# A fused graph and mixture-of-experts network on eight cores: the first group's x in two transfers, its x1 in two banks, signals per block, and a new order beside the expert steps

## The chip, the cores and the metric

The kernel runs as one program on all 8 cores of one Trainium2 chip (two dies of four cores). Each core takes 8 of the 64 graphs; no core talks to another. The metric is the device time of the slowest core, in microseconds, median of 3 runs.

## The reference

There are 64 graphs of 128 nodes with 128 features, fp32. Each goes through four residual layers:

```python
x = x + _L0_gnn_ref(_layernorm(x, axis=-1), adj, ...)   # ((1+eps)*x + adj@x) @ W1 + b1, relu, @ W2 + b2
x = x + _L0_ffn_ref(_layernorm(x, axis=-1), ...)        # 8 experts 128->256->128, gelu, top 2 of a linear gate
x = x + _L1_gnn_ref(_layernorm(x, axis=-1), adj, ...)   # five node groups among the first 25 nodes, two normalised graph convolutions
x = x + _L1_ffn_ref(_layernorm(x, axis=-1), ...)        # 8 experts 128->128->128, gelu, top 2, softmax weights
```

All eight experts are computed for every node and the two chosen are picked by a mask (layer 0) or by weights (layer 1).

## The kernel before

It is written in raw Bass: every engine has its own in-order stream of instructions and waits on semaphores by hand. The 8 graphs of a core are 4 groups of 2 (`SIZE = 2`). In brackets, below and in the text on the time, stands the group: stats0(1) is the layernorm statistics of group 1.

**The main loop.** `STEPS` lists 56 expert steps: 32 of the first layer's FFN (kind 0, 4 groups by 8 experts), 16 of the second on nodes that the graph layer leaves alone (kind 1), and 8 on the remaining rows (kind 2). In step i PE computes z (`z_mm`, three fp32r matmuls for each half, because weights and input are split into a high and a low part), ScalarE takes the gelu into `hid`, PE computes y two steps later (`y_mm`, `LAG = 2`), and VectorE adds y times the weight into x2 (`acc`). z has 2 PSUM banks, y has 3 (`y[0..2]`), and pa, pb, pc serve everything else.

**The work beside it.** Everything else is a set of small steps placed beside the main loop: `PE_PLACES`, `ACT_PLACES`, `DVE_PLACES` and `POOL_PLACES` hold (step, group, i, part), and `run_beside` issues them at that place. i = -1 is the prologue, before the first z. The tables alone set the order of each engine; a wait in one of these steps holds back all that is behind it on that engine.

**The prologue** of a group is: x lands; VectorE takes mean and variance (stats0: `bn_stats` L625, `bn_aggr` L628, variance plus eps L630); GpSimd takes the power -1/2 (L517); VectorE normalises (norm0, L636) and adds (1+eps) times the identity to the adjacency (eye, L646); PE aggregates (agg0, L889); ScalarE copies; PE multiplies by W1 (hid0, L896); ScalarE applies relu (L430); PE computes x1 = b2 (a matmul of ones with the bias row, L908) + hid W2 (L915); VectorE adds x (L664); then stats1, norm1, the transposes xt0 (PE L928), a high part on ScalarE (xt_hi) and a low part on VectorE (xt_lo, L671). The first z needs xt_hi(0) and the first low part of the expert weights (split(0), VectorE L788); its third matmul, L854, needs xt_lo(0). Two groups go through most of this before step 0, the other two beside the steps.

Between these steps PE runs `warm` matmuls on a tile of zeroes (46 in all, `WARM`), which compute nothing that is used. SyncE issues nearly all loads one after the other (`load_group`: x, then adj of a group), then weights in pieces of 256 KB, and b2_diag, the experts' second bias laid out as a diagonal, which ScalarE splits in step `b2` (a copy of 96x1024, line 408; profile name b_part<-b_diag).

Of the kernel before, what the change touches and what calls it, by code (L numbers as in the profile page):

```python
# [1162 lines left out]
```

## Time and profile before

| | us |
|---|---|
| median of 3 runs (lowest, highest) | 123.07 (122.88, 123.18) |
| the profiled execution, its own time | 123.78 |
| its span, slowest core (core 3) | 122.0 |
| spans of the other cores | 120.6 to 121.4 |

The profiled execution's time is 1.78 us above the longest span; that part lies around the first and the last instruction. It is 0.71 us slower than the median of the timed runs. On core 3 PE is busy for 115.7 us, 95% of the span, VectorE 77%, ScalarE 49%, GpSimd 15%. The granted TensorE clock is 1.0 on core 3 and between 0.997 and 1.0 on all cores. DMA is busy in the first 20 us (6.8 MB read) and nearly idle after. A busy PE in this profile is one with a matmul in flight, the warm matmuls among them.

### The profile page before, as it was taken

The page shows a single profiled execution, that of the slowest core. Times are in us where ns is not written, and L with a number is a line of the kernel's source. Part 1 is how long each engine was busy: PE and PEld are TensorE (multiplying, and loading weights), DVE is VectorE, ACT ScalarE, POOL GpSimd, SP SyncE. Part 2 cuts the span into 40 slices and gives each one's busy share as a digit, 9 for nine tenths or more (in the row PEclk, how much of TensorE's full clock was granted, in tenths as well). Part 3 has the DMA queues.
Part 4 walks back from the last instruction along what each step waited for, and adds up shares of the span by engine and source line. Part 5 has one row for each costly group of instructions (what it writes and reads, how often), then busy time and mean ns, then how long its engine had stood idle before and what let it go on. Part 6 is the DMA issues. An engine that isn't in the chain of part 4 may idle for free.

```text
span 122.0 us, 2668 instructions; the slowest of 8 cores (120.6 to 122.0 us)
## 1 busy us (share of the span) xinstructions
PE 115.7 (95%) x896; PEld 108.8 (89%) x896; DVE 93.5 (77%) x385; ACT 59.7 (49%) x132; POOL 18.7 (15%) x32
## 2 busy tenths in 40 slices
PE   6989995999999999999999999999999999999981
PEld 4667895899999989999999999999899999999970
DVE  0775987689777856969954648999979879998892
ACT  4233457937486553565554845654560251354530
POOL 4322200081230000202000005101330200312000
PEclk9999999999999999999999999999999999999999
DMA  4689999930000000000000000000000000100201
GB/s 107 169 253 285 284 267 418 307 143 2 0 8 0 8 17 0 5 0 11 0 5 0 0 13 13 0 5 7 4 0 8 0 0 10 55 0 0 68 5 43
DMA packets 4953, 7.68 MB, mean 63 GB/s; under 512 B 596, under 2 KB 3052, under 8 KB 4812
## 3 DMA queue, kind: packets, MB, share of 16 engines
q1 hardware_dynamic: 4792, 7.42, 20.1%
q8 instruction: 7, 0.11, 0.4%
q10 hardware_dynamic: 148, 0.10, 0.3%
q14 instruction: 6, 0.05, 0.2%
HBM read 6.79 MB, written 0.52 MB: 60 GB/s over the span
## 4 chain that ended last, share of the span: by engine, by line
PE 73%; DMA 8%; DVE 6%; SPq 6%; issue 2%; ACT 1%; DVEq 0%
PE y L876 32%; PE z L850 9%; DMA b_diag<-in_b_diag 8%; PE z L854 8%; PE z L851 8%; DVE out_r L582 2%; SPq L357 2%; PE pa L999 2%; SPq L354 2%; DVE out_c L582 2%; SPq L353 1%; PE pb L990 1%; PE pa L990 1%; PE pa L915 1%; PE pb L915 1%
## 5 line engine op out<-in xcount | busy, mean ns | idle before, releaser
L417 ACT ACTIVATE hid<-z,tiny 128x256 f32<-128x256 f32 (+1 forms) x88 | 42.8, 492 | 33.6 <-PE z L854 33.3
L876 PE MATMUL y<-stage,hid 128*128 128x128 f32 x384 | 58.4, 276 | 0.5 <-DVE out_c L582 0.3
L876 PEld LDWEIGHTS y<-stage,hid 128*128 128x128 f32 x384 | 51.5, 191 | 1.8 <-issue 1.1
L850 PE MATMUL z<-xt_hi,w_hi 128*128 128x256 f32 (+1 forms) x88 | 33.0, 375 | 1.2 <-ACT hid L417 1.2
L854 PE MATMUL z<-xt_lo,w_hi 128*128 128x256 f32 (+1 forms) x88 | 25.8, 293 | 0.0
L851 PE MATMUL z<-xt_hi,w_lo 128*128 128x256 f32 (+1 forms) x88 | 25.7, 292 | 0.0
L517 POOL TENSOR_TENSOR rstd<-var_eps,pow_half 128x2 f32<-128x2 f32 (+2 forms) x13 | 9.9, 763 | 77.1 <-DVE var_eps L630 77.1
L582 DVE SCALAR_TENSOR_TENSOR x<-y,weights,x 128x128 f32<-128x128 f32 x58 | 17.8, 345 | 3.3 <-PE y L876 2.3
L850 PEld LDWEIGHTS z<-xt_hi,w_hi 128*128 128x128 f32 x88 | 16.9, 192 | 1.7 <-issue 1.4
L851 PEld LDWEIGHTS z<-xt_hi,w_lo 128*128 128x128 f32 x88 | 16.9, 192 | 0.0
L854 PEld LDWEIGHTS z<-xt_lo,w_hi 128*128 128x128 f32 x88 | 16.6, 189 | 0.0
L582 DVE SCALAR_TENSOR_TENSOR out_r<-y,weights,out_r 128x128 f32<-128x128 f32 x48 | 13.7, 343 | 0.3
L1033 PE MATMUL y<-warm 128*128 128x256 bf16 x46 | 8.4, 350 | 1.1 <-DVE warm L820 1.1
L1033 PEld LDWEIGHTS y<-warm 128*128 128x128 bf16 x46 | 5.5, 124 | 2.7 <-DVE warm L820 1.1
L582 DVE SCALAR_TENSOR_TENSOR out_c<-y,weights,out_c 128x128 f32<-128x128 f32 x16 | 4.4, 345 | 0.3 <-PE y L876 0.2
L788 DVE TENSOR_TENSOR w_lo<-stage,w_hi 128x512 fp32r<-128x512 f32 x6 | 4.1, 685 | 0.0
L671 DVE TENSOR_TENSOR xt_lo<-pc,xt_hi 128x384 fp32r<-128x384 f32 (+1 forms) x3 | 1.5, 510 | 3.2 <-ACT xt_hi L408 3.2
L408 ACT ACTIVATE w_hi<-stage 128x512 fp32r<-128x512 f32 x6 | 3.7, 623 | 0.0
L529 POOL TENSOR_TENSOR power<-pow_base,exponent 128x3 f32<-128x3 f32 (+1 forms) x3 | 2.4, 812 | 8.0 <-DVE exponent L693 8.0
L625 DVE BATCH_NORM_STATS2 stats<-x_in 128x6 f32<-128x128 f32 x8 | 1.9, 278 | 2.2 <-DMA x_in<-in_x 2.2
L628 DVE BATCH_NORM_AGGREGATE mean_var<-stats 128x2 f32<-128x6 f32 x26 | 3.2, 166 | 0.5
L636 DVE TENSOR_SCALAR normed<-x_in,mean_var,rstd 128x128 f32<-128x128 f32 x8 | 2.4, 344 | 1.2 <-POOL rstd L517 1.2
(187 smaller groups left out, 144.4 us busy)
## 6 DMA issues: line engine op xcount, KB each, us to landing
stage<-in_e_w SPq DMA_DIRECT2D x12, 256.0 KB, 9.0
late_in<-in_late SPq DMA_DIRECT2D x1, 1408.0 KB, 13.4
x_in<-in_x SPq DMA_DIRECT2D x4, 128.0 KB, 4.3
adj<-in_adj SPq DMA_DIRECT2D x4, 128.0 KB, 5.2
b_diag<-in_b_diag SPq DMA_DIRECT2D x1, 384.0 KB, 10.1
out_rest<-out_r SPq DMA_DIRECT2D x2, 192.0 KB, 2.3
g_w<-in_g_w SPq DMA_DIRECT2D x2, 128.0 KB, 4.4
block<-in_block SPq DMA_DIRECT2D x1, 256.0 KB, 9.9
```

Source lines behind the costliest of these rows:

```text
L354: sp.dma_start(flat(adj[:, gs(n), :]), a["adj"][n]).then_inc(adj_loaded[n], 16)
L408: return nc.scalar.activation(dst, src, ACT.Copy)
L417: nc.scalar.activation(hid[:, q % HID_RING, 0:w], z[q % Z_RING][:, 0:w], ACT.Gelu, bias=bias)\
L517: nc.gpsimd.tensor_tensor(rstd[k][:, at], var_eps[k][:, at], pow_half[:, 0:at.stop - at.start], ALU.pow)\
L582: return V.scalar_tensor_tensor(out=to, in0=y_bank(i, part)[rows, j * P:(j + 1) * P], scalar=weights[kind][rows, n, 0, j, e:e + 1], in1=sr ...
L628: V.bn_aggr(mean_var[k][:, b, :], stats[k][:, b, :]).then_inc(ln[k]["moments"], 1)
L788: V.tensor_tensor(w_lo[:, at], stage[:, i, :], w_hi[:, at].bitcast(F32), ALU.subtract)\
L850: mm(dst, w_hi[:, cols], xt_hi[kind][:, span], start=True, stop=False)
L851: mm(dst, w_lo[:, cols], xt_hi[kind][:, span], start=False, stop=False)
L854: mm(dst, w_hi[:, cols], xt_lo[kind][:, span], start=False, stop=True).then_inc(s["z_ready"], 1)
L876: last = mm(y_bank(i, part)[:, j * P:(j + 1) * P], hid[:, q % HID_RING, j * P:(j + 1) * P], stage[:, piece, at:at + P], start=(c == 0), st ...
L1033: mm(y[1][:, 0:2 * P], warm[:, 0:P], warm[:, :], start=True, stop=True)
```

## The change

- x of group 0 is loaded as two transfers, one a graph, each with its own semaphore; `bn_stats` of graph 0 waits for the first alone. All later transfers of SyncE stand one issue further back.
- The layernorm signals once a block (`normed` after each graph), and agg0 and the transposes wait for their own block.
- x1 of group 0 is written to two banks, y[0] and y[2], one a graph; its bias matmuls are a step of their own (`bias` on PE), ahead of agg0(1); VectorE adds each graph after its own signal.
- The bias row comes from the host as a row and a signed remainder, so that VectorE forms it with one instruction in place of three.
- The tables are new. Warm matmuls are 46 as before, in pieces of 14 and sixteen times 2.

```diff
-WARM = (14, 10, 4) + (2,) * 9
+WARM = (14,) + (2,) * 16
...
-    ("stats0", 0, -1, 0), ("eye", 0, -1, 0), ("norm0", 0, -1, 0), ("bias", 0, -1, 0), ("stats0", 1, -1, 0),
+    ("stats0", 0, -1, 0), ("eye", 0, -1, 0), ("gate", 0, -1, 0), ("norm0", 0, -1, 0), ("stats0", 1, -1, 0),
+    ("bias", 0, -1, 0), ("eye", 1, -1, 0), ("norm0", 1, -1, 0), ("eye", 2, 0, 0), ("stats0", 2, 0, 1),
...
+        def x1_ps(b):
+
+
+            if b < SIZE:
+                return (y[0], y[2])[b][:, 0:P]
+            return bank[0][b // SIZE][:, b % SIZE * P:(b % SIZE + 1) * P]
...
-            load_group(0)
+
+            for b in range(SIZE):
+                sp.dma_start(x_in[:, b, :], a["x"][0, :, b * P:(b + 1) * P]).then_inc(x0_loaded[b], 16)
+            sp.dma_start(flat(adj[:, gs(0), :]), a["adj"][0]).then_inc(adj_loaded[0], 16)
...
                 for b in range(at.start, at.stop):
+                    if k == 0 and n == 0:
+                        dve.wait_ge(x0_loaded[b], 16)
+                    if k == 1 and n == 0:
+                        dve.wait_ge(s["x1_done"], b + 1)
                     V.bn_stats(stats[k][:, b, :], src[:, b, :]).then_inc(ln[k]["moments"], 1)
...
-                    last = V.tensor_scalar(normed[k][:, b, :], src[:, b, :], mean_var[k][:, b, 0:1],
-                                           rstd[k][:, b:b + 1], ALU.subtract, ALU.mult)
-                last.then_inc(ln[k]["normed"], 1)
+                    V.tensor_scalar(normed[k][:, b, :], src[:, b, :], mean_var[k][:, b, 0:1], rstd[k][:, b:b + 1],
+                                    ALU.subtract, ALU.mult).then_inc(ln[k]["normed"], 1)
...
-                link = chain(dve, s["b2_row_step"], 0)
-                link(V.tensor_tensor(b2_row_lo[:, :], g0_b2[:, :], b2_row_hi[:, :].bitcast(F32), ALU.subtract))
-                link(V.tensor_scalar(b2_row_lo[:, :], b2_row_lo[:, :], ident[0:2, 1:2], None, ALU.mult))
...
-                dve.wait_ge(s["x1_ps"], n + 1)
+                if n == 0:
+                    for b in range(SIZE):
+                        dve.wait_ge(s["x1_ps"], b + 1)
+                        V.tensor_tensor(x1[:, b, :], x1_ps(b), x_in[:, b, :], ALU.add).then_inc(s["x1_done"], 1)
+                    return
...
+            def x1_bias(_):
+                pe.wait_ge(s["ones_r_set"], 1)
+                pe.wait_ge(s["b2_row_done"], 1)
+                for b in range(SIZE):
+                    mm(x1_ps(b), ones_r[:, :], b2_row[:, :], start=True, stop=False)
...
                 for j in range(BLOCKS[k][n]):
+                    pe.wait_ge(ln[norm]["normed"], groups[k][n].start + j + 1)
```

VectorE, from the end of norm0(0) to the norm of x1(0). The three adj rows in each list are eye(0) above the part shown, eye(1) and eye(2). Before:

```order
L652 TENSOR_TENSOR b2_row_lo<-g0_b2,b2_row_hi 2x128
L653 TENSOR_SCALAR b2_row_lo<-b2_row_lo,tiny 2x128
L654 SCALAR_TENSOR_TENSOR b2_row<-b2_row_hi,tiny,b2_row_lo 2x128
...
L646 SCALAR_TENSOR_TENSOR adj<-tiny,eps_col,adj 128x256
L636 TENSOR_SCALAR normed0<-x_in,mean_var0,rstd0 128x128 x2
...
L630 TENSOR_SCALAR var_eps0<-mean_var0 128x2
L664 TENSOR_TENSOR x1<-pa,x_in 128x256
...
L636 TENSOR_SCALAR normed0<-x_in,mean_var0,rstd0 128x128 x2
L646 SCALAR_TENSOR_TENSOR adj<-tiny,eps_col,adj 128x256
L636 TENSOR_SCALAR normed1<-x1,mean_var1,rstd1 128x128 x2
```

And in the change:

```order
L664 SCALAR_TENSOR_TENSOR b2_row<-b2_row_hi,tiny,g0_b2 2x128
L659 SCALAR_TENSOR_TENSOR adj<-tiny,eps_col,adj 128x256
L650 TENSOR_SCALAR normed0<-x_in,mean_var0,rstd0 128x128 x2
L659 SCALAR_TENSOR_TENSOR adj<-tiny,eps_col,adj 128x256
...
L644 TENSOR_SCALAR var_eps0<-mean_var0 128x2
L676 TENSOR_TENSOR x1<-y0,x_in 128x128
L676 TENSOR_TENSOR x1<-y2,x_in 128x128
...
L650 TENSOR_SCALAR normed1<-x1,mean_var1,rstd1 128x128 x2
L650 TENSOR_SCALAR normed0<-x_in,mean_var0,rstd0 128x128 x2
```

The bias row has moved from ahead of stats0(1) to behind it and is one instruction; eye(2) has moved from behind x1 to ahead of it; norm0(2) from ahead of norm1(0) to behind it.

PE, prologue, from the first warm matmuls to the transposes of xt0(0) and what follows them. Before:

```order
L1033 MATMUL y1<-warm 128x256 x24
L889 MATMUL pa<-adj,normed0 128x128 x2
L1033 MATMUL y1<-warm 128x256 x4
...
L889 MATMUL pc<-adj,normed0 128x128 x2
L908 MATMUL pa<-b2_row,ones_r 128x256
L915 MATMUL pa<-g0_w2,hid0_t 128x128 x4
L896 MATMUL pc<-agg0_t,g0_w1 128x256 x2
L1033 MATMUL y1<-warm 128x256 x12
```

And in the change:

```order
L1052 MATMUL y1<-warm 128x256 x22
L904 MATMUL pa<-adj,normed0 128x128 x2
L1052 MATMUL y1<-warm 128x256 x6
...
L922 MATMUL y0<-b2_row,ones_r 128x128
L922 MATMUL y2<-b2_row,ones_r 128x128
L1052 MATMUL y1<-warm 128x256 x2
L904 MATMUL pc<-adj,normed0 128x128 x2
L933 MATMUL y0<-g0_w2,hid0_t 128x128 x2
L933 MATMUL y2<-g0_w2,hid0_t 128x128 x2
L911 MATMUL pc<-agg0_t,g0_w1 128x256 x2
L1052 MATMUL y1<-warm 128x256 x10
```

The bias matmuls have moved ahead of agg0(1); two warm matmuls from behind hid0(1) and two from ahead of agg0(0) stand elsewhere in the prologue.

ScalarE at the first gelus (hid<-z). Before:

```order
L417 ACTIVATE hid<-z0,tiny 128x256
L417 ACTIVATE hid<-z1,tiny 128x256
L408 ACTIVATE b2_part<-b2_diag 96x1024
```

And in the change, from the fifth gelu on:

```order
L440 ACTIVATE hid0_t<-pb,tiny 128x256 x2
L427 ACTIVATE hid<-z0,tiny 128x256
L418 ACTIVATE w_hi<-stage 128x512
L427 ACTIVATE hid<-z1,tiny 128x256
L427 ACTIVATE hid<-z0,tiny 128x256
L418 ACTIVATE b2_part<-b2_diag 96x1024
```

The copy of b2_diag has moved from behind the second gelu to behind the seventh. On PE, agg0(2)'s hid0(2) stands at (0, 2) in place of (1, 1), xt0(1) at (3, 2) in place of (5, 2), and b2mix0(0), which needs b2_diag, at (4, 3) in place of (2, 3).

## Rows read from the trace of the kernel before

**Rows 1.** Spans and granted clock of three of the eight cores.
```profile
core 3: 122.0 us, clock 1.000
core 4: 120.6 us, clock 0.999
core 5: 121.4 us, clock 1.000
```

**Rows 2.** Busy time by stretch, core 3; columns PE, PEld, DVE, ACT, POOL, clock, DMA.
```profile
5.00:10.00 5.00, 4.32 (x23) 3.04 (x21) 3.85 (x17) 1.29 (x3) 1.22 (x2) 1.00 0.89 238
...
22.00:40.00 18.00, 18.00 (x149) 17.40 (x148) 14.60 (x59) 11.78 (x28) 4.60 (x5) 1.00 0.20 67
...
80.00:100.00 20.00, 19.89 (x152) 19.37 (x151) 17.29 (x69) 8.35 (x17) 3.27 (x4) 1.00 0.02 4
```

**Rows 3.** Chain that ended last, core 3, 14 to 24 us: start, length, what.
```profile
8.65 10.11 DMA b_diag<-in_b_diag
...
18.79 1.06 ACT b_part L408
...
20.35 0.36 PE z L850
```

**Rows 4.** Waits of PE: core 3 from 5 us, core 5 from 18 us.
```profile
PE z L850 <- ACT hid L417: 1.2, 1, 1.2
...
PE z L850 <- ACT hid L417: 0.3, 1, 0.3
```

**Rows 5.** Chain that ended last, core 4, 0 to 20 us.
```profile
9.38 0.71 PE pc L889 x4
10.09 0.31 PE pa L908
...
12.36 1.31 PE y L1033 x12
...
15.28 0.44 PE y L1033 x4
```

**Rows 6.** Timeline of core 5: start, length, engine, line, out<-in.
```profile
7.24 0.47 DVE L625 BATCH_NORM_STATS2 stats<-x_in 128x6 f32<-128x128 f32 x2
...
9.17 0.60 DVE L636 TENSOR_SCALAR normed<-x_in,mean_var,rstd 128x128 f32<-128x128 f32 x2 [0.60 <-POOL rstd L517]
...
9.83 0.71 PE L889 MATMUL pc<-adj,normed 128*128 128x128 f32 x4 [1.02 <-DVE normed L636]
...
10.78 1.16 PE L915 MATMUL pa<-g_w,hid_t 128*128 128x128 f32 x8
...
11.97 0.42 DVE L664 TENSOR_TENSOR x<-pa,x_in 128x256 f32<-128x256 f32 x1 [1.32 <-PE pa L915]
...
14.24 0.61 DVE L636 TENSOR_SCALAR normed<-x,mean_var,rstd 128x128 f32<-128x128 f32 x2
...
16.69 0.36 PE L854 MATMUL z<-xt_lo,w_hi 128*128 128x256 f32 x1
```

**Rows 7.** DMA issues: size, us from issue to landing; core 5, then core 3.
```profile
x_in<-in_x SPq DMA_DIRECT2D x1, 128.0 KB, 5.0
...
adj<-in_adj SPq DMA_DIRECT2D x1, 128.0 KB, 5.0
...
x_in<-in_x SPq DMA_DIRECT2D x1, 128.0 KB, 2.5
adj<-in_adj SPq DMA_DIRECT2D x1, 128.0 KB, 2.5
...
adj<-in_adj SPq DMA_DIRECT2D x1, 128.0 KB, 5.4
```

**Rows 8.** SyncE's queue on core 5: issue time, length.
```profile
2.12 0.43 SPq L353 DMA_DIRECT2D x_in<-in_x  x1
...
4.01 0.43 SPq L354 DMA_DIRECT2D adj<-in_adj  x1
```

**Rows 9.** Timeline of core 3, PE alone: the third matmul of the first z.
```profile
16.24 0.36 PE L854 MATMUL z<-xt_lo,w_hi 128*128 128x256 f32 x1
```

More of the change, by code:

```diff
@@ L321, in program @@
         ex = [{k: sem(f"ex{n}_{k}") for k in both + (layer1 if n else ())} for n in range(3)]
-        x_loaded = [sem(f"x_loaded{n}") for n in range(GROUPS)]
+        x0_loaded = [sem(f"x0_loaded{b}") for b in range(SIZE)]
+        x_loaded = [x0_loaded[-1]] + [sem(f"x_loaded{n}") for n in range(1, GROUPS)]
         adj_loaded = [sem(f"adj_loaded{n}") for n in range(GROUPS)]
@@ L427, in hid0_half @@
                 if n >= 2:
-                    act.wait_ge(s["x1_ps"], n - 1)
+                    act.wait_ge(s["x1_ps"], n - 2 + SIZE)
                 act.wait_ge(s["hid0_ps"], n * HALVES + (HALVES if n else c + 1))
@@ L492, in _ @@
             act.dma_start(tiny[:, :], a["tiny"]).then_inc(s["tiny_loaded"], 16)
-            act.dma_start(g0_b2[:, :], a["g0_b2"]).then_inc(s["b2_row_loaded"], 16)
+            act.dma_start(g0_b2[:, :, :], a["g0_b2"]).then_inc(s["b2_row_loaded"], 16)
             act.wait_ge(s["pool_consts"], 1)
@@ L500, in _ @@
             act.wait_ge(s["b2_row_loaded"], 16)
-            copy(b2_row_hi[:, :], g0_b2[:, :]).then_inc(s["b2_row_hi"], 1)
+            copy(b2_row_hi[:, :], g0_b2[:, 0, :]).then_inc(s["b2_row_hi"], 1)
             run_beside(steps, ACT_BESIDE, -1, 0)
@@ L611, in norm_stats @@
                 at, src = ln_groups[k][n], ln_source[k]
-                if k == 0:
+                if k == 0 and n:
                     dve.wait_ge(x_loaded[n], 16)
-                if k == 1:
-                    dve.wait_ge(s["x1_done"], n + 1)
+                if k == 1 and n:
+                    dve.wait_ge(s["x1_done"], n + SIZE)
                 if k == 2:
@@ L914, in x1_mm @@
                     for c in range(HALVES):
-                        last = mm(bank[0][n][:, k * P:(k + 1) * P], hid0_t[:, n % 2, c, k * P:(k + 1) * P], g0_w2[:, c, :],
-                                  start=False, stop=(k == SIZE - 1 and c == HALVES - 1))
-                last.then_inc(s["x1_ps"], 1)
+                        last = mm(x1_ps(n * SIZE + k), hid0_t[:, n % 2, c, k * P:(k + 1) * P], g0_w2[:, c, :], start=False,
+                                  stop=(c == HALVES - 1 and (n == 0 or k == SIZE - 1)))
+                    if n == 0 or k == SIZE - 1:
+                        last.then_inc(s["x1_ps"], 1)
             def xt_mm(k, n):
                 norm = (1, 3, 4)[k]
-                pe.wait_ge(ln[norm]["normed"], n + 1)
                 if k == 1:
@@ L1035, in _ @@
             steps = {"warm": keep_warm,
-                     "agg0": agg0, "hid0": hid0, "hid0_end": lambda n: hid0_half(n, 1), "x1": x1_mm,
+                     "agg0": agg0, "hid0": hid0, "hid0_end": lambda n: hid0_half(n, 1), "bias": x1_bias, "x1": x1_mm,
                      "xt0": lambda n: xt_mm(0, n), "xt1": lambda n: xt_mm(1, n), "xt2": lambda n: xt_mm(2, n),
@@ L1067, in constants @@
             "rank": np.tile(np.arange(E, 0, -1, dtype=np.float32), (P, 1)),
+            "sign": np.where(np.arange(P) == 0, 1, -1).astype(np.float32).reshape(P, 1),
             "slot_group": slot_group, "sel_pack": sel_pack}
@@ L1095, in layout @@
                 slot_b2[slot + k] = v["L1_gnn_b2"][g]
+    g0_b2 = np.broadcast_to(v["L0_gnn_b2"], (2, 2, P)).copy()
+    g0_b2[0, 1] = 0
     b2_diag = np.zeros((TERMS[1], PACK, E, 2, PACK, P), adj.dtype)
```

43 lines of the change are left out of this document (20 added, 23 removed), and 65 rows, old and new, of tables (ACT_PLACES, DVE_PLACES, PE_PLACES, POOL_PLACES).

## The prediction

> **What bounds the kernel now.** I read the spans of the cores first. In the profiled execution core 3 ends at 122.0 us, core 5 at 121.4 and core 4 at 120.6 [rows 1]. All have the same work, so the spread is made of waits. The table of busy time by stretch shows where no wait is: on core 3 PE is busy 18.00 of 18.00 us from 22 to 40, and 19.89 of 20.00 from 80 to 100 [rows 2]. After 22 us the kernel is a full PE until the tail, so each microsecond by which the main loop starts earlier, or that is not lost before 22 us, should come off the end. Two places are left, both early.
>
> The first is a stall. On core 3 the chain runs through the load of b2_diag, issued at 8.65 and landed 10.11 us later; ScalarE then copies it for 1.06 us, from 18.79, and only then takes the gelu that the z matmul at 20.35 waits for [rows 3]. PE is idle for 1.2 us there on core 3 and for 0.3 on core 5 [rows 4]; on core 4 the load is earlier and PE has no such wait.
>
> The second is the prologue. On core 4 the chain is PE itself from 9.38 us: agg0(1), the bias (0.31), and further down 12 warm matmuls (1.31) and 4 more (0.44) [rows 5]. PE could not start agg0(1) earlier, since norm0(1) on VectorE was late. Core 5 shows the same: stats0(1) at 7.24, norm0(1) at 9.17, agg0(1) at 9.83 after an idle PE of 1.02, x1(0) at 10.78, its add at 11.97, norm1(0) at 14.24, the third z matmul at 16.69 [rows 6].
>
> **The change part by part.** I work on core 5, whose loads are late but which hardly stalls, then on core 3.
>
> *Later issues.* SyncE issues x(1) at 2.12 and adj(2) at 4.01, four issues on [rows 8], so one issue costs 0.47 us. The extra transfer puts every later load up to 0.47 back; where the DMA engines are the limit it costs nothing. I keep 0 to 0.45 as bounds. x(1) lands at 2.12 + 5.0 = 7.1 on core 5 [rows 7, 8], so at 7.1 to 7.55 now.
>
> *The split of x(0).* On core 3 x (issued first) and adj (one issue later) both land 2.5 us after their issue [rows 7]. The second half now takes adj's slot: at worst it lands 0.45 later than x did, and its `bn_stats` starts about 0.2 later than now, as it runs second anyway; at best it costs nothing. I take 0.1 late, no gain. On core 5 it doesn't reach the end, since stats0(1) waits for x(1). The Trainium skill (DMA: Bandwidth & Descriptors, section Anatomy of one DMA) gives a fixed part of about 2.0 us for a copy on GpSimd's path, plus bytes over 436 GB/s. By that, as an estimate, 64 KB less saves 0.15 us while the later issue costs three times as much, which speaks against this split; the row's equal 2.5 us agree with a cost that is mostly fixed. The sum would be the same within 0.1.
>
> *stats0(1) to norm0(1).* The three bias instructions between norm0(0) and stats0(1) go away, but on core 5 x(1) was only just in time: start 7.1 to 7.55 in place of 7.24. From there to norm0(1) it is 9.17 - 7.24 = 1.93 us [rows 6], with GpSimd's power inside; the one bias instruction and eye(1) hide behind that power. So norm0(1) starts at 9.03 to 9.48.
>
> *x1(0) on PE.* Before, x1(0) came 10.78 - 9.17 = 1.61 after norm0(1). Now the first agg0(1) matmul runs beside the second normalisation, and the bias is done before. The second normalisation ends 0.60 after the start, PE takes some 0.06 to begin and a quarter microsecond for one product (half of the 0.71 less its tail): 0.91. x1(0) starts at 9.94 to 10.39, a gain of 0.4 to 0.8, of which 0.31 is the bias [rows 5].
>
> *From x1(0) to the first z, on PE.* Before, 10.78 to 16.69 for the third z matmul, 5.91 us. Two warm matmuls fewer at 1.31 / 12 = 0.11 each [rows 5] leave 5.69. Third z: 15.6 to 16.1. A wait that appears in this row would add to it, so VectorE has to be followed as well.
>
> *The same, on VectorE.* After norm0(1) comes eye(2), which waits for adj(2): 4.01 + 5.0 = 9.0, or 9.45 [rows 7, 8]. VectorE is there at 9.55 to 10.0, so it doesn't wait. eye takes 0.4 and stats0(2) 0.9 (by the same steps of group 1), so the adds of x1(0) start at 10.9 to 11.3, before 11.97. Two adds of one graph cost about 0.2 more than one of two (0.42 [rows 6]; an estimate from the 0.60 of a pair of one-graph instructions); the rest of 14.24 - 11.97 stays, so norm1(0) starts at 13.3 to 13.8. Then norm1(0), norm0(2), w_lo, xt_lo: 0.5 + 0.5 + 0.6 + 0.4, and z's third matmul at 15.4 to 15.9. That is as long as PE's way; PE's 15.6 to 16.1 holds. Core 5 gains 0.6 to 1.1, middle 0.85.
>
> *Core 3.* eye(2) does wait here: adj(2) lands at 4.01 + 5.4 = 9.4 [rows 7, 8], up to 9.85. The adds start 1.3 later, 10.75 to 11.2, and by the same VectorE way the third z is at 15.3 to 15.75, which on core 3 was at 16.24 [rows 9]: 0.5 to 0.95. A core on which x(1) and adj(2) land early gains more, but isn't the slowest.
>
> *b2_diag.* ScalarE now copies it behind the seventh gelu. Six gelus and the steps between put that about 5 us behind the first z, at 20 us; it landed at 8.65 + 10.11 = 18.76 on core 3. So the wait goes, 1.2 us on core 3 and 0.3 on core 5. The copy still holds ScalarE for 1.06 us [rows 3], but by then PE has y matmuls to put between two z; I count nothing, and bound it by 0 and 0.3. b2mix0(0), which needs it, moved two steps down and x2's add with it; y has three banks, which just covers that.
>
> *The rest* of the tables moves steps by one to five places where PE is full and no row shows who would be late. Bounds: -0.2 to +0.5. I take 0.
>
> **Sum.** Core 3: 122.0 - 1.2 - (0.5 to 0.95) = 119.8 to 120.3. Core 5: 121.4 - 0.3 - (0.6 to 1.1) = 120.0 to 120.5. Slowest 120.25, plus the 1.78 around the span: 122.0 for an execution like the profiled one (123.78). The timed runs lie 0.71 lower, at 123.07; less the 1.78 that is a span of 121.3, core 5's, so they seem to be executions without core 3's long stall. From there the gain is 0.3 + 0.85 = 1.15: **121.9 us**. Both ways meet.
>
> **Rivals.**
>
> *The loads eat it.* The chain now leans on x(1) and adj(2), with stats0(2) and the adds of x1(0) queued behind eye(2). If a core's loads land later than any here, by 0.5 us beyond my bounds, its main loop starts only 0.1 to 0.6 earlier than before and the stall's 0.3 is all that is sure: 122.5. For it: adj(2)'s 5.4 on one core and 5.0 on another [rows 7], and the later issues. Against: from 5 to 10 us, when these two land, the DMA engines are 0.89 busy [rows 2], so the data and not the issue mostly sets the landing.
>
> *The start is earlier and the time comes back.* PE, busy without a gap from 22 us, is fed by VectorE. In the change VectorE has x1(1)'s add, stats0(3), split(1), stats1(1), the first expert choice and norm1(1) in a row, about 5 us, while PE reaches xt0(1), two steps earlier than before, some 5.6 us behind the first z. The cover is 0.4 us. If VectorE is 1 us late, 0.6 us returns: 122.5, within 0.3 to 0.6% of before. Weights that land late act likewise.
>
> *Slower.* The same place, larger: PE stands in order before xt0(1), and everything is behind it. The gain of 1.15 is gone when VectorE is 1.55 us late, and at 2.1 late (the first choice waiting on score0, with b2's split of 1.2 us behind it and the adds of y after that, so that y's three banks run full as well) the time is 123.6. Against it: score0 was on time before, and all its inputs are earlier.
>
> *The order after 22 us* has a better tail, or the stall on timed runs was larger than on core 5: 121.2.
>
> **How the numbers follow.** The forecast has 0.58, with its own range 121.5 to 122.4. The loads eat it: 0.14. The time comes back in part: 0.12. Slower: 0.08. Better than forecast: 0.08. To hold 8 in 10 the range takes the forecast, the better case's near part and the two cases at 122.5: 121.2 to 122.8. A run of this kernel can tell 0.3%, 0.37 us, from no change. Faster than 122.7: the forecast, the better case and over half of the two at 122.5, 0.79. Within 0.3%: 0.13. Slower: 0.08.
>
> **What would show it.** In the changed profile: the first z's third matmul at 15.3 to 16.1 on the late cores (0.5 to 1.1 earlier on each); x1(0) on PE about 0.9 behind norm0(1); no PE wait on a gelu behind b2_diag; eye(2) waiting for adj(2) on some cores; PE full after 22 us. The first `bn_stats` pair ends no earlier than before. I am wrong if z starts where it did, if PE has new idle time at xt0(1) or at the fifth y, or if the first-layer steps after 22 us show gaps. A PE clock that rises later, since 22 and not 24 warm matmuls stand ahead of agg0(0), would show as longer warm matmuls behind it.

## The result, and the profile after

The changed kernel takes 122.02 us (median of four runs, 121.89 to 124.25), the kernel before 123.12 beside it (122.88 to 123.31): ratio 0.9911, 95% interval 0.9889 to 0.9933. In some runs of most kernels here one core does its first matmuls in double the time and ends about 2 us late, so beside the time I compare the span of the median core, averaged over the runs left after the slow ones.

The profiled execution of the changed kernel takes 122.01 us. Three of its cores:

```profile
core 3: 119.6 us, clock 1.000
core 5: 120.2 us, clock 1.000
core 7: 120.2 us, clock 1.000
```

Against [rows 1] core 3 is 2.4 us shorter, core 5 is 1.2 shorter, and all eight lie within 0.6 us, where they spread over 1.4 before. Busy time by stretch on core 5, columns as in [rows 2]:

```profile
16.00:22.00 6.00, 6.00 (x52) 5.88 (x51) 5.20 (x26) 5.07 (x12) 1.36 (x2) 1.00 1.06 334
22.00:40.00 18.00, 18.00 (x147) 17.13 (x146) 15.60 (x62) 10.05 (x25) 1.70 (x2) 1.00 0.20 71
...
85.00:90.00 5.00, 4.36 (x32) 3.93 (x31) 4.03 (x18) 2.36 (x5) 2.39 (x3) 1.00 0.01 2
```

PE is full from 16 to 22 us: the waits of [rows 4] are gone. But from 85 to 90 us 0.64 is idle, and the waits of PE on core 5 have a row that the prediction didn't expect, the one on hid (wait in all, times, longest):

```profile
PE pa L904 <- DVE normed L650: 0.8, 1, 0.8
PE y L891 <- ACT hid L427: 0.6, 1, 0.6
PE pc L904 <- DVE normed L650: 0.5, 1, 0.5
```

The row on hid is there on all cores; so is a smaller one of 0.3 us, at 107 us, for xt_lo, where the kernel before has one of 0.3 for out_c. The start, in the timeline of core 5, as [rows 6] (VectorE first, then PE):

```profile
2.93 0.67 DVE L639 BATCH_NORM_STATS2 stats<-x_in 128x6 f32<-128x128 f32 x2 [1.93 <-DMA x_in<-in_x]
...
5.16 0.48 DVE L659 SCALAR_TENSOR_TENSOR adj<-tiny,eps_col,adj 128x256 f32<-128x256 f32 x1 [1.01 <-DMA adj<-in_adj]
...
6.88 0.49 DVE L639 BATCH_NORM_STATS2 stats<-x_in 128x6 f32<-128x128 f32 x2 [0.64 <-DMA x_in<-in_x]
...
9.09 0.60 DVE L650 TENSOR_SCALAR normed<-x_in,mean_var,rstd 128x128 f32<-128x128 f32 x2 [0.60 <-POOL rstd L527]
...
10.88 0.61 DVE L676 TENSOR_TENSOR x<-y,x_in 128x128 f32<-128x128 f32 x2
...
13.18 0.60 DVE L650 TENSOR_SCALAR normed<-x,mean_var,rstd 128x128 f32<-128x128 f32 x2 [0.81 <-POOL rstd L527]
```

```profile
10.10 1.06 PE L933 MATMUL y<-g_w,hid_t 128*128 128x128 f32 x8
...
14.35 0.38 PE L947 MATMUL pa<-tiny,normed 128*128 128x128 f32 x2
...
15.70 0.36 PE L869 MATMUL z<-xt_lo,w_hi 128*128 128x256 f32 x1
```

Third z matmul at 15.70 against 16.69; on core 3 at 15.12 against 16.24 [rows 9]. Over the eight cores its mean goes from 16.37 to 15.55. **Span less third z** is the measure for all that follows: 104.3 to 104.5 before on the three cores without a stall (0, 2, 4), 104.4 to 104.6 after on all eight. Of the 1.11 us by which the mean span fell (121.14 to 120.03), 0.82 is the earlier start and 0.29 what lies behind it: the stall, 0.32 as a mean over the cores, less some hundredths.

VectorE now stands 1.01 us for adj(0) ahead of eye(0). It stands 0.6 to 1.5 on the eight cores, before starting eye(0) at 5.16 to 5.95 us. On core 7 this load is in the chain that ended last:

```profile
1.18 0.41 SPq L368
...
1.64 4.21 DMA adj<-in_adj
...
5.95 0.48 DVE adj L659
```

It was the second load, landing 2.5 us after its issue on core 3 [rows 7]. As third it takes 4.2 here, and 3.5 to 4.2 on the eight cores.

Core 7 shows one thing more. Its norm0(1) starts at 9.15, but agg0(1) only at 9.74, and PE doesn't wait ahead of it: PE comes straight from agg0(0), its warm matmuls, hid0(0) and the bias, 2.81 us from agg0(0) to agg0(1). It is the same on cores 1, 2 and 3. There adj(0) sets the start; on cores 4, 5 and 6, where PE waits 0.2 to 0.5 us for norm0(1), x(1) does.

### The profile page after: what moved, and what is told of

Read it like the earlier page. It is cut to its first block, busy times and chain, and to the rows that moved or that the text cites. A ratio compares the mean times of both kernels' runs of the same rounds, so it can differ in the third digit from the quotient of the medians.

```text
span 120.2 us, 2670 instructions; the slowest of 8 cores (119.6 to 120.2 us)
## 1 busy us (share of the span) xinstructions
PE 114.0 (95%) x897; PEld 107.9 (90%) x897; DVE 93.6 (78%) x384; ACT 59.6 (50%) x132; POOL 18.2 (15%) x32
## 4 chain that ended last, share of the span: by engine, by line
PE 85%; DVE 6%; DMA 4%; issue 1%; SPq 1%; ACT 0%; DVEq 0%
PE y L891 34%; PE z L865 10%; PE z L869 9%; PE z L866 9%; DMA adj<-in_adj 4%; DVE out_r L592 3%; PE y L1052 2%; PE pa L1018 2%; PE pa L911 1%; PE pb L911 1%; PE pb L1009 1%; PE pa L1009 1%; PE pa L904 1%; PE pa L933 1%; PE pb L933 1%
## 5 line engine op out<-in xcount | busy, mean ns | idle before, releaser
L1052 PEld LDWEIGHTS y<-warm 128*128 128x128 bf16 x46 | 5.0, 116 | 3.2 <-DVE warm L835 1.1
L539 POOL TENSOR_TENSOR power<-pow_base,exponent 128x3 f32<-128x3 f32 (+1 forms) x3 | 2.4, 806 | 15.3 <-DVE exponent L708 15.3
L650 DVE TENSOR_SCALAR normed<-x,mean_var,rstd 128x128 f32<-128x128 f32 x8 | 2.4, 343 | 1.1 <-POOL rstd L527 1.1
```

What stands on the lines that cost most here:

```text
L650: V.tensor_scalar(normed[k][:, b, :], src[:, b, :], mean_var[k][:, b, 0:1], rstd[k][:, b:b + 1], ALU.subtract, ALU.mult).then_inc(ln[k]["n ...
L1052: mm(y[1][:, 0:2 * P], warm[:, 0:P], warm[:, :], start=True, stop=True)
```

## The experiments

All numbers are in one table; "start" is the third z matmul, mean over the cores of the profiled execution (a core of the late kind left out), "rest" the span less that. Each batch (e1 to e4, e5 to e8, e9 to e11, e12) has the kernel before beside it: median 123.36, 123.99, 123.32 and 123.36 us, span of the median core 120.97, 121.14, 120.94 and 121.01 (each to 0.1). The start is from one execution each: among the five kernels with the prologue of the change (itself, e4, e5, e10, e11) it is 15.35 to 15.56, among the four with the one of before 16.37 to 16.55. A difference of 0.2 in it shows nothing by itself, and neither does one of 0.2 in the median core from batch to batch.

```
run                     time    ratio, 95% interval      median core  start  rest
changed kernel          122.02  0.9911 [0.9889, 0.9933]  119.97       15.55  104.5
e1_whole_x              122.07  0.9888 [0.9838, 0.9938]  119.86       15.38  104.5
e2_before_split         124.05  1.0039 [1.0016, 1.0062]  121.39       16.74  104.4+stall
e3_before_b2_late       123.96  1.0051 [1.0021, 1.0081]  121.83       16.39  105.4
e4_agg1_back            123.05  0.9962 [0.9919, 1.0005]  120.18       15.56  104.7
e5_stats2_behind        122.41  0.9896 [0.9855, 0.9938]  120.24       15.41  104.8
e6_adj_on_act_queue     121.91  0.9879 [0.9803, 0.9955]  119.65       15.08  104.5
e7_no_warm_before_x1    123.34  0.9897 [0.9844, 0.9950]  119.80       15.34  104.4
e8_before_b2_late2      123.65  1.0012 [0.9978, 1.0045]  121.51       16.55  105.0
e9_before_b2_load_early 122.91  0.9974 [0.9944, 1.0005]  120.71       16.40  104.3
e10_stats3_behind       122.82  0.9942 [0.9903, 0.9981]  119.94       15.35  104.4
e11_one_signal_x1       122.23  0.9936 [0.9900, 0.9973]  119.96       15.44  104.5
e12_best                121.77  0.9874 [0.9851, 0.9896]  119.62       15.09  104.5
```

### What the split costs: two runs

In the changed kernel, x(0) whole again:

```
-for b in range(SIZE):
-    sp.dma_start(x_in[:, b, :], a["x"][0, :, b * P:(b + 1) * P]).then_inc(x0_loaded[b], 16)
+sp.dma_start(flat(x_in[:, gs(0), :]), a["x"][0]).then_inc(x0_loaded[0], 16)
```

> The changed kernel with one edit: the first group's x is again one transfer, so adj(0) is second in SyncE's queue, issued at about 1.17 us. Theory (the split costs a place in the queue): adj(0), which landed at 5.1 to 5.9 us in the changed kernel, lands again at about 3.7 as in the kernel before; eye(0) waits for nothing; norm0(0) starts at 5.4 to 5.8 instead of 5.6 to 6.4; x(1) lands 0.3 to 0.5 earlier, so VectorE's waits for it (0.2 to 0.6 us on cores 0, 4, 5, 6) go too. The third z matmul starts 0.2 to 0.5 us earlier (15.0 to 15.5), and the time is 121.5 to 121.8. Rival (the split is harmless, as the prediction had it at 0.1): landings are set by what the queues carry, the third z matmul stays at 15.4 to 15.8, and the time is 121.9 to 122.1.

And in the kernel before, the split alone:

```
-load_group(0)
+for b in range(SIZE):
+    sp.dma_start(x_in[:, b, :], a["x"][0, :, b * P:(b + 1) * P]).then_inc(x0_loaded[b], 16)
+sp.dma_start(flat(adj[:, gs(0), :]), a["adj"][0]).then_inc(adj_loaded[0], 16)
```

> The kernel before with one edit: the first group's x as two transfers, one a graph, with a wait for each ahead of its bn_stats; every other order as before. Theory (the split costs a place in the queue): adj(0) is third, lands at 5.1 to 5.9 instead of 3.7, eye(0) and norm0(0) start 0.2 to 0.9 us later, and norm0(1) and the third z matmul follow by 0.1 to 0.5 us on most cores: 123.2 to 123.6. Rival (split at 0.1 or less, its cost hidden behind bias_rows and eye(1), which the old order has in the same stretch): 123.0 to 123.15. That it gains (first bn_stats earlier): below 123.0.

Alone, the split makes the kernel before slower by 0.39%, interval 0.16 to 0.62%; the start moves back by 0.37 us, the median core by 0.42. That is the theory's cost, though the time of 124.05 lies above its 123.2 to 123.6: the kernel before was itself at 123.36 in this batch. The timeline of e2's core 5:

```profile
5.80 0.48 DVE L651 SCALAR_TENSOR_TENSOR adj<-tiny,eps_col,adj 128x256 f32<-128x256 f32 x1 [1.65 <-DMA adj<-in_adj]
...
9.53 0.60 DVE L641 TENSOR_SCALAR normed<-x_in,mean_var,rstd 128x128 f32<-128x128 f32 x2 [0.59 <-POOL rstd L520]
```

eye(0) stands 1.65 us for adj(0) and norm0(1) starts at 9.53 against 9.17 [rows 6]. In the changed kernel the loss is smaller. With x whole, eye(0) starts at 4.3 to 4.8 us, as the theory had it, but stats0(1) then waits for x(1) on every core but two, as on core 5:

```profile
4.33 0.48 DVE L658 SCALAR_TENSOR_TENSOR adj<-tiny,eps_col,adj 128x256 f32<-128x256 f32 x1
...
6.46 0.48 DVE L638 BATCH_NORM_STATS2 stats<-x_in 128x6 f32<-128x128 f32 x2 [0.44 <-DMA x_in<-in_x]
```

The start comes 0.17 earlier, the median core 0.11, no more than the measurement can tell. So the expected 121.5 to 121.8 was missed: with one late load removed, the next one still held the start, and what the split costs in the changed kernel lies between nothing and 0.2.

### The b2_diag stall: three runs, two of them misses

First, in the kernel before, the steps on b2_diag moved behind (ScalarE's to step 3, VectorE's to 4, TensorE's b2mix0(0) to 4, VectorE's b2add0(0) to 5):

```
 ACT: -("b2", 0, 0, 3)                          +("b2", 0, 3, 0)
 DVE: -("b2", 0, 2, 0), ("b2add0", 0, 2, 2)     +("b2", 0, 4, 0), ("b2add0", 0, 5, 0)
 PE:  -("b2mix0", 0, 2, 3)                      +("b2mix0", 0, 4, 3)
```

> The kernel before with one edit: the three steps that read b2_diag (ScalarE's and VectorE's b2, TensorE's b2mix0(0), VectorE's b2add0(0)) stand two to three expert steps later; the prologue is untouched. Theory (the stall's worth is its length on the slowest core, and the start is the rest): TensorE's waits for the gelu behind b2_diag, 1.23 us on core 3, 0.58 on core 1, 0.37 on core 6, 0.28 on core 5, go; core 5 then ends last, third z matmul at 16.7, and the time is 0.3 to 0.5 less, 122.6 to 122.8. Rival (the stall is paid back later, or its place is taken by another wait, since the VectorE and ScalarE orders are fitted to it): 123.0 to 123.2.

It was slower, by 0.6 us on the time and 0.86 on the median core. The waits of PE from 16 to 32 us on core 3:

```profile
PE pa L955 <- DVE b_part L734: 1.8, 1, 1.8
```

The old stall is gone, and one of 1.3 us or more stands in its place on every core: VectorE reached its part only behind x1(2). So VectorE's part went to step 3, ahead of that, and b2mix0(0) to step 5:

```
 DVE: -("b2", 0, 2, 0), ("b2add0", 0, 2, 2)     +("b2", 0, 3, 2), ("b2add0", 0, 5, 0)
 PE:  -("b2mix0", 0, 2, 3)                      +("b2mix0", 0, 5, 1)
```

> The kernel before, with the steps on b2_diag moved as in the run above of this kind, but each where its engine is free: ScalarE's behind hid0(2), VectorE's behind norm1(1), TensorE's b2mix0(0) at step 5. That one had put VectorE's step behind x1(2), where TensorE stood 1.3 us for it on every core. Theory (the stall's worth is its length): with no new wait, the waits of 1.23 us on core 3 and 0.3 to 0.6 on cores 1, 5 and 6 go, the median core stays at 121.0 to 120.8 and the slowest falls to that of the latest start: 122.5 to 122.8 for the time. Rival (any later place meets another full stretch of VectorE): 123.1 or more, with a new wait on all cores.

The rival came true again in kind: the time can't be told from that of before (interval 0.9978 to 1.0045), but the median core is 0.37 later and the rest is 105.0 on all cores, of which PE shows 0.4 as agg0(3) waiting for norm0(3), now behind b2's 1.2 us on VectorE. Both runs say that the stall can't be moved away by its own steps; neither says what it was worth. For that the load was moved, and no engine's order:

```
+sp.dma_start(b2_diag[:, :, :], a["b2_diag"]).then_inc(s["b2_loaded"], 16)
 load_piece(2)
 load_piece(W1_PIECES + 2)
-sp.dma_start(b2_diag[:, :, :], a["b2_diag"]).then_inc(s["b2_loaded"], 16)
```

> The kernel before with one edit, and all engines' orders untouched: b2_diag is loaded two weight pieces (512 KB) earlier in SyncE's queue. Theory (the stall behind b2_diag is worth its length on the cores that have it, nothing else in the middle of the kernel): b2_diag lands 1 to 1.6 us earlier, at 14.8 to 17.2 us; TensorE's waits of 0.3 to 1.2 us at 18 to 21 us go on all cores; every core's span is its third z matmul plus 104.3 to 104.4, so the median core falls from 121.0 to 120.8 and the slowest from 121.6 to about 121.1: time 0.3 to 0.5 less than that of the kernel before on this chip (122.7 to 122.9). Rival (a load must come late: the two pieces, now later, hold split 2 or the y matmuls of experts 4 and 5 instead): no gain, with a new wait of ScalarE or TensorE on a piece at 20 to 26 us.

On core 3, which had stood 1.2 us:

```profile
17.64 1.05 ACT L408 ACTIVATE b_part<-b_diag 96x1024 fp32r<-96x1024 f32 x1
```

```profile
16.00:22.00 6.00, 6.00 (x47) 5.62 (x47) 5.38 (x20) 4.94 (x12) 0.00 (x0) 1.00 1.05 359
```

ScalarE copies at 17.64 instead of 18.79 [rows 3], waiting for nothing, and PE is full. Every core's rest is 104.3 to 104.4. The median core fell from 120.94 to 120.71, each to 0.05: the stall is worth 0.2 on a middle core. The time fell from 123.32 to 122.91, by 0.41, but the interval of the ratio touches 1 (0.9944 to 1.0005), so this size is likely and not shown.

### The wait at 86 us: three runs

The trace puts it down to a gelu, so the first try was to give PE other work there, agg1 one place earlier:

```
-("agg1", 0, 38, 3)
+("agg1", 0, 38, 2)
```

> The changed kernel with one edit: TensorE's agg1 (the four matmuls of the packed graphs) stands again ahead of the y matmuls of step 38, as in the kernel before, and not behind them. In the changed kernel's trace TensorE waits 0.6 us at 86 us on every core for a gelu that nothing covers. Theory (this wait is what the new late order costs, and nothing later takes its place): it goes, and the time is 0.4 to 0.6 us less, 121.4 to 121.6. Rival (the work just moves: agg1 or hid1 then waits for its own input, or the tail is held by VectorE's accumulation at 101 to 108 us): 121.9 to 122.1.

The wait stayed at 0.6 and the rest grew by 0.25. It was wrong twice: this place lies inside the y matmuls, behind the wait, and the gelu isn't what they wait for. On core 5 of the changed kernel, ScalarE, then VectorE, and last the y matmuls that wait:

```profile
83.52 0.58 ACT L427 ACTIVATE hid<-z,tiny 128x384 f32<-128x384 f32 x1 [0.38 <-PE z L869]
84.71 0.58 ACT L427 ACTIVATE hid<-z,tiny 128x384 f32<-128x384 f32 x1 [0.61 <-PE z L869]
```

```profile
84.02 0.67 DVE L639 BATCH_NORM_STATS2 stats<-x_full 128x6 f32<-128x128 f32 x3
...
85.76 0.86 DVE L592 SCALAR_TENSOR_TENSOR out_r<-y,weights,out_r 128x128 f32<-128x128 f32 x3
```

```profile
86.50 0.91 PE L891 MATMUL y<-stage,hid 128*128 128x128 f32 x6 [0.64 <-ACT hid L427]
```

These y matmuls need the gelu of two steps back, begun at 83.52 and done 2.4 us before them, and a free y bank out of three. That bank is freed by the second part of an accumulation (two of the three at 85.76), which the changed order puts behind both the statistics of the full blocks and those of the packed ones, 84.02 to 85.76. So, in the changed kernel, the packed ones behind it:

```
-("stats3", 1, 36, 1), ("stats2", 1, 36, 1)
+("stats3", 1, 36, 1), ("stats2", 1, 36, 3)
```

> The changed kernel with one edit in its late order: of the two LayerNorm statistics that VectorE does at step 36 between the first and the second part of an accumulation, the one of the packed blocks (0.65 us) stands behind the second part, and GpSimd's two rstd steps are swapped to match. Theory: the 0.6 us for which TensorE stands at 86 us is a wait for a free y bank, that is for the second part of that accumulation, which VectorE starts 1.6 us late behind the statistics; the gelu that the trace names was done 2.4 us before. The accumulation then ends 0.65 us earlier and the wait goes: time 121.4 to 121.7, span of the median core 119.3 to 119.5 instead of 119.95. Rival 1 (it is the gelu, as the trace says): the wait stays at 0.6 and the time at 122.0. Rival 2 (norm2 or norm3 now comes late for agg1 or xt1): the wait moves to 87 to 89 us, same time.

Waits of PE on core 5, 84 to 92 us:

```profile
PE pb L997 <- DVE normed L650: 0.6, 1, 0.6
```

The row on hid is gone (cores 0, 3, 5 and 6), with nothing changed but VectorE's order and, to match it, that of GpSimd's two powers, which shows the cause: it was VectorE and the bank, and not the gelu. But agg1 stands as long for its norm (rival 2), and the rest is 104.8. The other way round, the full blocks' statistics behind:

```
-("stats3", 1, 36, 1), ("stats2", 1, 36, 1)
+("stats2", 1, 36, 1), ("stats3", 1, 36, 3)
```

> The changed kernel with one edit: at step 36 the statistics of the packed blocks (0.65 us) stay ahead of the accumulation's second part, those of the three full blocks (about 1 us) go behind it. With the other one behind it, the wait at 86 us went and agg1 waited 0.6 us for the norm of the packed blocks in its place. Theory (two needs on VectorE at once: the y bank and agg1's input; this order serves both): neither wait is there, the norm of the full blocks comes 0.3 to 0.6 later but still before TensorE's xt1(1); median core 119.4 to 119.6, time 121.4 to 121.6. Rival (VectorE has no room there in any order; xt1(1) or score1(1) takes the wait): median core 119.9 to 120.2, time 122.0 or more.

Again the row is agg1's, 0.5 to 0.6, and rest and median core are those of the changed kernel. So neither order of the two serves both needs.

### What holds the start: two runs

First the 10 warm matmuls between hid0(1) and x1(1) out of the changed kernel (five places of two):

```
-("warm", 9, -1, 0), ("warm", 10, -1, 0), ("warm", 11, -1, 0), ("warm", 12, -1, 0), ("warm", 13, -1, 0)
```

> The changed kernel without the 10 warm matmuls that stand between hid0(1) and x1(1) on TensorE. In the changed kernel they run from 11.86 to 13.05 us on core 5, x1(1) behind them to 14.35, and the transposes of norm1(0), whose input is ready at 13.4, come behind x1(1). Theory (TensorE's own queue holds the third z matmul): x1(1) starts as soon as its hid0 is there, at about 12.6, the transposes follow at 13.7 to 13.9, and the third z matmul is 0.3 to 0.6 earlier: 121.4 to 121.7. Rival (relu of hid0(1) on ScalarE holds x1(1), the warm matmuls only fill a wait): same start, 122.0. Second rival: the idle time lets the clock fall, and matmuls behind it double in length: 122.3 or more.

PE then stands 0.9 us for ScalarE's hid_t ahead of x1(1), on each core, and from norm1(0) to the third z it is 2.43 us in place of 2.52. The first rival holds: these matmuls fill a wait, at a cost of 0.09. The start and the median core are 0.2 earlier than in the changed kernel, which is within what differs from execution to execution and from batch to batch: e5, in the same batch, has a median core of 119.9 once its 0.3 of longer rest is taken off, for the 119.8 here. Then VectorE's row was made later:

```
-dve.wait_ge(s["x1_ps"], b + 1)
+dve.wait_ge(s["x1_ps"], SIZE)
```

> The changed kernel with one edit: VectorE's two adds of x1(0) both wait for the second graph's x1, as with one bank and one signal. The first add then starts at about 11.2 instead of 10.9 us on late cores, norm1(0) at 13.5 instead of 13.2. Theory of the prediction (TensorE's row, which must pass x1(1) before the transposes of norm1(0), and VectorE's row end within 0.2 us of each other): the third z matmul moves by 0.1 to 0.3, time 122.1 to 122.3. Rival A (TensorE's row holds it alone: transposes stand behind x1(1) until 14.35 while norm1(0) is ready at 13.8): no change, 121.9 to 122.1. Rival B (VectorE's row holds it): the full 0.3 to 0.4, 122.3 to 122.5.

Core 5 of this kernel:

```profile
11.24 0.49 DVE L676 TENSOR_TENSOR x<-y,x_in 128x128 f32<-128x128 f32 x2 [0.23 <-PE y L933]
...
13.42 0.60 DVE L650 TENSOR_SCALAR normed<-x,mean_var,rstd 128x128 f32<-128x128 f32 x2 [0.81 <-POOL rstd L527]
```

```profile
14.39 0.38 PE L947 MATMUL pa<-tiny,normed 128*128 128x128 f32 x2
...
15.73 0.36 PE L869 MATMUL z<-xt_lo,w_hi 128*128 128x256 f32 x1
```

norm0(1) is at 9.13. From there to norm1(0) it is 4.29, against 4.09 in the changed kernel; from norm0(1) to the third z it is 6.60, against 6.61. Median core and start are unchanged. Rival A: the transposes stand behind x1(1) in PE's order, and norm1(0) has 0.2 us and more to spare. A signal for each block of x1(0) is worth nothing here.

### The loads of the start

adj(0) behind tiny in ScalarE's queue, x(0) whole:

```
 act.dma_start(tiny[:, :], a["tiny"]).then_inc(s["tiny_loaded"], 16)
+act.dma_start(flat(adj[:, gs(0), :]), a["adj"][0]).then_inc(adj_loaded[0], 16)
```

> The changed kernel with the first group's x as one transfer and adj(0) issued by ScalarE, second in its queue, so that all later loads of SyncE are issued two places (0.9 us) earlier than in the changed kernel. Theory (a place in SyncE's queue is what the start waits for): x(1), which lands at 6.1 to 6.8 us with one transfer and holds stats0(1), lands 0.3 to 0.5 earlier; third z matmul at 14.7 to 15.2 us, time 121.4 to 121.8. Rival (landings are set by how much the queues carry at once, since x(1), issued at 2.1 instead of 2.6 us, came only 0.2 earlier when the split was undone): x(1) still lands at 6.1 to 6.8, third z matmul at 15.2 to 15.5, 121.9 to 122.1.

stats0(1) starts at 5.75 to 6.74 us on seven cores, about 0.3 earlier than with x whole alone, and the start is 15.08, half a microsecond before that of the changed kernel. Still adj(0) came late on some: eye(0) waited 1.30 us on core 7 and stood at 6.23 on core 6.

Last, with x(0) whole, g0_w1, first read at 7.3 us, goes to ScalarE's queue instead, and adj(0) stays second on SyncE's. Ahead of agg0(0) stand 24 warm matmuls again. Of the edit (the one that makes x(0) whole is as in e1):

```
-WARM = (14,) + (2,) * 16
+WARM = (14, 2, 2, 2, 4) + (2,) * 12
-sp.dma_start(g0_w1[:, :], a["g0_w1"]).then_inc(s["w1_loaded"], 16)
+act.dma_start(g0_w1[:, :], a["g0_w1"]).then_inc(s["w1_loaded"], 16)
```

> What the runs point to, in one kernel: the changed kernel with the first group's x as one transfer, adj(0) second and x(1) third in SyncE's queue (x(1) issued at 1.65 us, two places earlier than in the changed kernel), g0_w1 behind tiny in ScalarE's queue (it is first read at 7.3 us), and two more warm matmuls ahead of agg0(0), 24 as in the kernel before. Theory: eye(0) starts at 4.3 to 4.8 us on every core, norm0(1) at 8.3 to 8.8, agg0(1) at 8.7 to 9.2, and the third z matmul 6.1 us behind it at 14.8 to 15.3; median core 119.3 to 119.6 against 119.95, time 121.4 to 121.7. With adj(0) early TensorE stands for less than 1 us ahead of agg0(0), so the runs in which one core does its first matmuls at double length, and ends 1.5 to 2.3 us late, are again as rare as with the kernel before (17 of 126 runs so far, against 24 of 57 of kernels with the changed start and the split x). Rival (TensorE's row from norm0(0) binds, and the earlier x(1) gives nothing): median core 119.8 as with one transfer alone, time 121.9; and if the order of the first loads has no part in the late cores, about 4 in 10 runs are still above 123.

Core 5, VectorE and then PE:

```profile
6.36 0.48 DVE L638 BATCH_NORM_STATS2 stats<-x_in 128x6 f32<-128x128 f32 x2
...
8.56 0.60 DVE L649 TENSOR_SCALAR normed<-x_in,mean_var,rstd 128x128 f32<-128x128 f32 x2 [0.60 <-POOL rstd L526]
```

```profile
15.18 0.36 PE L868 MATMUL z<-xt_lo,w_hi 128*128 128x256 f32 x1
```

stats0(1) follows norm0(0) and waits for nothing, here and on all cores but one. The time is 121.77 us (121.73 to 121.90 in five runs), ratio 0.9874, interval 0.9851 to 0.9896: beyond the changed kernel by 0.35 us on the median core (119.97 to 119.62), a little short of the expected 121.4 to 121.7. Each against the kernel before in its own batch, the median core gains 1.39, where e10 and e11, with the prologue of the change, gain 1.0. What part the load order has in this and what part the two warm matmuls was not separated. And eye(0) stood at 4.3 to 4.8 us, as expected, on four cores only: on core 7 it started at 5.56, with adj(0) second in the queue and 4.3 us under way.

## Why the prediction held, and where it didn't

**The sum.** It gave 121.9 by a start 0.85 earlier and 0.3 of stall. Measured: 122.02, with 0.82 and 0.29 on the mean core. The slowest core was put at 120.25, and is 120.2; core 3, put at 119.8 to 120.3, is at 119.6. The two terms are right in kind. That the first is right to 0.03 is in part luck, since two errors in it cancel: on core 5 stats0(1) started at 6.88, 0.2 to 0.7 earlier than reckoned, and the row behind it took 0.28 longer, so that norm0(1) stood at 9.09, within the forecast 9.03 to 9.48. And on four cores this row wasn't the one that set the start: it was adj(0), by PE's own row from agg0(0) on.

**The split, "0.1 late, no gain", and on core 5 nothing: reckoned on the wrong transfer.** The prediction followed the second half of x and the loads from x(1) on, and didn't price adj(0), which the extra issue pushes from second to third place. There it lands 3.5 to 4.2 us after its issue instead of 2.5 [rows 7]. Alone (e2) this costs 0.37 us of start; in the changed kernel, where x(1) would be the next to be late, 0.2 at most (e1). That the 0.1 is near the latter is luck. The first `bn_stats` pair did end earlier, at 3.60 on core 5 (2.93 + 0.67) for 4.17, which the prediction denied, and it bought nothing, as eye(0) and the first norm behind it wait for adj(0). On the fixed part of a transfer: the first half of x lets `bn_stats` start at 2.93 to 3.09 us on the eight cores, where the whole x let it start at 3.23 to 3.69, 0.4 later on the mean. By bytes over bandwidth, as the Trainium skill (DMA: Bandwidth & Descriptors, section Anatomy of one DMA) has it for GpSimd's path, the estimate for half the bytes is 0.15 less; the trace shows more. The prediction saw its mostly fixed cost borne out by a row in which two loads take 2.5 us, but both have 128 KB, so the row couldn't tell.

**x(1) and the later issues.** Bounded at 0 to 0.45 later; on core 5 it was issued 0.47 later (2.59) and was there for stats0(1) at 6.88, 0.36 earlier than before. So it landed outside its bounds, on the early side, and the issue alone doesn't set the landing, as the rival's counter-argument had it; nor does it count for nothing, since e1 and e6, which issue x(1) earlier, have stats0(1) earlier. In the kernel before, x(1) hardly held stats0(1): VectorE reached it 3.55 us behind stats0(0) on core 3 as on core 5. Eye(2) waited for adj(2) on no core. That part of the core 3 estimate (adds 1.3 late, start 15.3 to 15.75) fell: core 3 started at 15.12.

**stats0(1) to norm0(1), taken as 1.93: mis-sized by 0.28.** It is 9.09 - 6.88 = 2.21, and 8.56 - 6.36 = 2.20 in e12. The bias instruction was said to hide behind GpSimd's power. It does run beside it, but the power gets longer. Rows of GpSimd on core 5, before, and then after, the latter with VectorE's eye(1):

```profile
8.27 0.86 POOL L517 TENSOR_TENSOR rstd<-var_eps,pow_half 128x2 f32<-128x2 f32 x1 [2.47 <-DVE var_eps L630]
10.73 0.70 POOL L517 TENSOR_TENSOR rstd<-var_eps,pow_half 128x2 f32<-128x2 f32 x1 [1.60 <-DVE var_eps L630]
```

```profile
4.24 0.71 POOL L527 TENSOR_TENSOR rstd<-var_eps,pow_half 128x2 f32<-128x2 f32 x1 [2.20 <-DVE var_eps L644]
7.93 1.12 POOL L527 TENSOR_TENSOR rstd<-var_eps,pow_half 128x2 f32<-128x2 f32 x1 [2.98 <-DVE var_eps L644]
...
8.02 0.47 DVE L659 SCALAR_TENSOR_TENSOR adj<-tiny,eps_col,adj 128x256 f32<-128x256 f32 x1
```

The same 256 powers take 0.70 alone, 0.86 behind the start of eye(1), and 1.12 behind the start of the bias instruction, which eye(1) follows without a gap. Core 3 of e10 has the same order, but there eye(1) starts only 0.12 us after the bias instruction has ended (7.29):

```profile
7.13 0.73 POOL L527 TENSOR_TENSOR rstd<-var_eps,pow_half 128x2 f32<-128x2 f32 x1 [2.14 <-DVE var_eps L644]
...
7.41 0.48 DVE L659 SCALAR_TENSOR_TENSOR adj<-tiny,eps_col,adj 128x256 f32<-128x256 f32 x1
7.90 0.60 DVE L650 TENSOR_SCALAR normed<-x_in,mean_var,rstd 128x128 f32<-128x128 f32 x2
```

The power takes 0.73, and from stats0(1) at 6.08 to norm0(1) it is 1.82 in place of 2.21. Core 0 of e6 is the same (0.72 and 1.82). So the 0.28 is this lengthening. It would be won back on cores that x(1) holds; on core 3 of e10 it isn't, since PE, on its own row, reaches agg0(1) only at 8.96.

**x1(0) on PE, 0.91 behind norm0(1):** 10.10 - 9.09 = 1.01, 0.6 better than before, as forecast within 0.1. **PE from x1(0) to the third z, 5.69:** 5.60. **Two rows of equal length, from x1(0) on:** no. VectorE has more than 0.2 us to spare (e11), and PE's own row is held by ScalarE's relu ahead of x1(1) rather than by warm matmuls (e7). The separate signals of x1(0) thus carry no part of the gain. By the rows, what carries it is the bias ahead of time and agg0(1) started beside the norm, 0.50 behind norm0(1) in place of 0.66, with x1(0) directly behind. The latter needs the signal a block of the layernorm; no run took that signal or the second bank away, so their worth is read from the rows and not tried.

**b2_diag:** the wait went on all cores, and the later copy, at 20.96 on core 5, costs PE nothing from 16 to 22 us (bound 0 to 0.3). That it is worth 0.3 on the time: e9 gives 0.4, with an interval that touches no change.

**The rest, taken as 0:** 0.1 to 0.15 worse than the 104.3 of e9. There is a new 0.6 at 86 us that no step foresaw, and most of it must be regained elsewhere; where, the runs don't show. So this term holds as a sum of things that the prediction didn't see. The two other orders tried there (e5, e10) gained nothing.

**The rivals:** no wait appeared at xt0(1) or the fifth y; of the loads, adj(0), which the rival didn't name, ate a part.

## What to carry to other kernels

- An extra transfer at the head of a queue is priced by the loads behind it, above all by the one that crosses from "early" to "late": ask which consumer stands first for it, and follow every row that it starts, not only the one that was last before.
- If a load comes late for a step in a tuned order, try to move the load before the step. Here moving the load alone gained 0.2 us on the median core, and moving the steps alone lost 0.9 and 0.4 on it in two places.
- When a wait names an engine, check by the times whether that engine had finished. A wait for a free bank looks like one for the data.
